# The spread of a gathered group's sums to lanes: two rounded products in place of one in full precision

## The edit

The sums are copied out of the bank in the rounded format (`mid`), and VectorE subtracts that copy from the bank into a second tile (`rest`). The spread is a product of the ones-and-zeros matrix, now in the rounded format too, with `mid` and a second with `rest`, added up in the same bank. The semaphore `s_mid` counts two steps per group. The tiles lie at the same addresses as before, declared in the new type; `rest` is new.

```diff
@@ build
-                step_w=sb("step_w", [P, STEPS], F32, g), step_off=sb("step_off", [P, STEPS], I32, g),
+                step_w=sb("step_w", [P, STEPS], F32, g), off_at=here(), step_off=sb("step_off", [P, STEPS], I32, g),
@@ convolutions
-        place = d["place"][:, 0:2 * P].bitcast(F32).rearrange("p (k n) -> p k n", k=2)
...
-                         mid=c["step_off"][:, 256:256 + 2 * D].bitcast(F32).rearrange("p (k d) -> p k d", k=2), spread=place,
+                         mid=nc.alloc_sbuf_tensor_at("mid_h", [P, 2, D], F32R, offset=c["off_at"] + 4 * 256),
+                         rest=sb("rest_h", [P, 2, D], F32R, own), spread=nc.alloc_sbuf_tensor_at("spread_h", [P, 2, P], F32R, offset=c["place_at"]),
@@ layers_hybrid, TensorE, lanes(l, h)
                 if m >= 1:
-                    pe.wait_ge(d["s_mid"], m)
+                    pe.wait_ge(d["s_mid"], 2 * m)
@@ layers_hybrid, TensorE, spread(l, h)
-                pe.wait_ge(d["s_mid"], m + 1)
+                pe.wait_ge(d["s_mid"], 2 * (m + 1))
                 if m >= 1:
                     pe.wait_ge(r["s_add"], 2 * (EG + m))
-                pe.matmul(gathered_lanes(), d["spread"][0:k, m % 2, :], d["mid"][0:k, m % 2, :],
-                          start=True, stop=True).then_inc(d["s_spread"], 1)
+                pe.matmul(gathered_lanes(), d["spread"][0:k, m % 2, :], d["mid"][0:k, m % 2, :], start=True, stop=False)
+                pe.matmul(gathered_lanes(), d["spread"][0:k, m % 2, :], d["rest"][0:k, m % 2, :],
+                          start=False, stop=True).then_inc(d["s_spread"], 1)
@@ layers_hybrid, VectorE, kept(l, h)
                 v.tensor_scalar(d["spread"][:, m % 2, :], c["lane"][:, :], c["target"][:, x:x + 1], None, ALU.is_equal)
                 v.tensor_copy(d["mid"][0:k, m % 2, :], gathered_sums(0, k)).then_inc(d["s_mid"], 1)
+                v.wait_ge(d["s_mid"], 2 * m + 1)
+                v.tensor_tensor(d["rest"][0:k, m % 2, :], gathered_sums(0, k), d["mid"][0:k, m % 2, :].bitcast(F32),
+                                ALU.subtract).then_inc(d["s_mid"], 1)
```

## The computation

```python
n = x.shape[0]
row, col, norm = _gcn_norm(edge_index, n, x.dtype)
for i in range(N_LAYERS):                      # 3
    h = x @ W[i]
    msg = h[row] * norm[:, None]
    h = jax.ops.segment_sum(msg, col, num_segments=n) + b[i]
    mu = jnp.mean(h, axis=-1, keepdims=True)
    var = jnp.mean((h - mu) ** 2, axis=-1, keepdims=True)
    h = (h - mu) * jax.lax.rsqrt(var + LN_EPS) * gamma[i] + beta[i]
    x = jax.nn.relu(h)
```

## Baseline

| | |
|---|---|
| median of 3 runs | 3756.32 us (3753.6 to 3761.97) |
| the profiled execution | 3759.3 us, its span 3756.4 us |
| TensorE (PE) busy | 3107.6 us, 83% |
| weight loads (PEld) | 2428.3 us, 65% |
| VectorE (DVE) busy | 1718.7 us, 46% |
| ScalarE (ACT) busy | 1487.3 us, 40% |
| GpSimd (POOL) busy | 2546.5 us, 68% |
| spread, L3101 | first at 2047.3 us, last at 3585.7 us |

### Its profile

The page is one execution under the profiler, slowest core; times in us unless marked ns, Lnnn a source line. Parts: engine busy times, 40 slices in busy tenths (PEclk is TensorE's granted clock), DMA queues, the critical chain, the costliest instruction groups (busy, mean ns, idle before and its releaser), DMA issues. The chain is left out here.

```text
span 3756.4 us, 46820 instructions
## 1 busy us (share of the span) xinstructions
PE 3107.6 (83%) x15077; PEld 2428.3 (65%) x15077; DVE 1718.7 (46%) x5139; ACT 1487.3 (40%) x2884; POOL 2546.5 (68%) x2604
## 2 busy tenths in 40 slices
PE   2666666666658999999966999989999899999869
PEld 1455445455547888888855777767666576666548
DVE  5356656534462111111155344444343457777853
ACT  3333333343333222222234555555444555656510
POOL 6777777777774767776756777757777667777700
PEclk7788888888879999999988999999999999999979
DMA  7444444444423655666565555555555555555543
GB/s 210 141 130 140 130 129 136 132 130 138 125 90 123 203 202 206 217 216 203 202 224 167 166 166 166 165 154 157 163 164 161 165 163 166 164 166 170 156 167 116
DMA packets 396968, 609.31 MB, mean 162 GB/s; under 512 B 81647, under 2 KB 295318, under 8 KB 395942
## 3 DMA queue, kind: packets, MB, share of 16 engines
q1 hardware_dynamic: 274182, 317.02, 26.1%
q0 software_dynamic: 115808, 279.40, 25.3%
q10 hardware_dynamic: 6720, 9.74, 0.8%
HBM read 509.58 MB, written 96.33 MB: 161 GB/s over the span
## 5 line engine op out<-in xcount | busy, mean ns | idle before, releaser
L3032 POOL DMA_INDIRECT rows_h<-table,step_src x1138 | 1119.0, 983 | 440.5 <-issue 351.3
L3073 PE MATMUL bank_g<-rows_hl,counts_h 128*128 128x512 f32 x3773 | 1008.9, 413 | 8.1 <-ACT counts_h L3236 7.9
L981 POOL DMA_INDIRECT rows_r<-table,step_src x782 | 751.9, 962 | 240.0 <-issue 239.0
L3073 PEld LDWEIGHTS bank_g<-rows_hl,counts_h 128*128 128x128 f32 x3773 | 708.7, 189 | 182.2 <-issue 19.9
L1012 PE MATMUL bank_r<-rows_r,hots_r 128*128 128x257 f32 x1564 | 508.0, 473 | 357.6 <-ACT rows_r L994 315.7
L1012 PEld LDWEIGHTS bank_r<-rows_r,hots_r 128*128 128x128 f32 x1564 | 342.5, 233 | 487.1 <-ACT rows_r L994 238.4
L3236 ACT ACTIVATE counts_h<-piece_h 128x896 fp32r<-128x896 uint8 x539 | 507.6, 948 | 305.5 <-PE bank_g L3073 303.3
L994 ACT ACTIVATE rows_r<-rows_r,step_w 128x256 f32<-128x256 f32 x782 | 333.3, 497 | 624.7 <-DMA rows_r<-table,step_src 624.7
L1902 POOL DMA_INDIRECT kept_A<-one_d,place_d x424 | 422.0, 995 | 127.4 <-issue 126.8
L1982 ACT ACTIVATE h_e<-pH_e,prm_e 128x256 f32<-128x256 f32 (+1 forms) x456 | 165.1, 473 | 585.1 <-PE pH_e L2008 585.1
L2008 PE MATMUL pH_e<-xe_e,w_e 128*128 128x256 f32 (+1 forms) x1824 | 384.4, 364 | 2.3 <-DVE xe_e L1959 2.3
(11 more groups left out here) (397 smaller groups left out, 3862.6 us busy)
## 6 DMA issues: line engine op xcount, KB each, us to landing
w_e<-in_L_ffn_W SPq DMA_DIRECT2D x114, 1024.0 KB, 5.5
piece_h<-kept_A SPq DMA_DIRECT2D x539, 112.0 KB
kept_A<-zero_r SPq DMA_DIRECT2D x189, 112.0 KB
rows_h<-table,step_src POOLq DMA_INDIRECT x1138
table<-ACC SPq DMA_DIRECT2D x51, 256.0 KB
kept_sw<-vec_g SPq DMA_DIRECT2D x49, 256.0 KB, 2.5
rows_r<-table,step_src POOLq DMA_INDIRECT x782, 2.8
b_e<-in_L_ffn_b SPq DMA_DIRECT2D x57, 128.0 KB, 6.1
```

What stands on the lines that cost most here:

```text
L981: nc.gpsimd.indirect_dma_start(out=r["rows"][:, x, 0:D], out_offset=None, in_=r["table"][:, :], in_offset=bass.IndirectOffsetOnAxis(ap=c[" ...
L3032: nc.gpsimd.indirect_dma_start(out=d["rows"][:, x, :], out_offset=None, in_=tables[l - 1][:, :], in_offset=bass.IndirectOffsetOnAxis(ap=c[ ...
L3073: mm = pe.matmul(sums, d["counts"][:, n % CV, u, :], both.both(ORDER[j] * PC + u), start=(opens and i >= RINGED[l]), stop=(j == PT - 1 and ...
```

## Timing with the edit

Change in run time: +0.14%.

The changed kernel takes 3761.1 us (median of 20 runs, 3755.06 to 3767.93) against 3754.31 us before (20 runs, 3748.64 to 3765.22): ratio 1.0014, 95% interval 1.0008 to 1.0021, which is 3 to 8 us slower. I had forecast 3748 us.

What follows compares the result with a forecast made beforehand. The prediction took TensorE to bound the first pass, gathers the second, and a mixture the third. Gains of 8 us, 1 or 2 us and about nothing, less longer last waits, summed to about 8 us less: 3748 us, between 3738 and 3764.

Steps and rivals of the forecast that it cites:

- TensorE's saving: Spread of each of 143 groups: two rounded products cost about 0.24 us for 0.42 us, saving 0.18 us, 26 us in all.
- The first pass: First pass over the second graph, 45 groups: TensorE is busy without a gap, so shorter spreads gain 8 us.
- The second pass: Second pass over the second graph: GpSimd's gathers pace it, so shorter spreads gain only 1 or 2 us.
- The wait of each pass's last spread: End of each pass over the second graph: the last spread waits half a microsecond longer.
- The third pass: Third pass over the second graph, mixed in its bounds: would gain 3 us and lose about as much to VectorE.
- 81% busy: VectorE's busy share at 3400 to 3500 us, in the third pass, read from the profile before the change.
- The forecast's risk: Third pass: VectorE delays the node chain and the bank's release, 53 times about 0.4 us; 3770 us, slower given 0.18.
- The slower case: Third pass: VectorE's delays, 53 times about 0.4 us, make the kernel take 3770 us; slower by over 0.2% given 0.18.

Runs made afterwards that it cites:

- the products alone: The changed kernel with VectorE's subtraction left out in all passes, the second rounded product reading the copied sums again: 3741.89 us, ratio 0.9966.

## Looking back

### Why the prediction was wrong

The cause of the outcome: in the third pass VectorE's time is on the path that paces the pass, and the change puts 53 subtractions there. With them left out in that pass alone the kernel took 3738.95 us (0.9962 of the time before); with them it takes 1.0014. That difference, 0.0052 of 3755 us, is 19.5 us for 53 operations, 0.37 us each. Beside spreads in full precision the same 53 subtractions cost 0.0033, 12.4 us: a kernel with the subtraction in all passes and the old spread took 3766.25 us (1.0033), and its first two passes were as long as before to 2 us. On VectorE they take 27 us in either kernel (from the start of the copy to that of the addition, 66.0 us for 39.0 in 52 groups).

- **TensorE's saving, put at 0.18 us a spread: right.** A row of 27 dense products behind a spread went from 6.62 to 6.44 us. The two costs it was the difference of were both low: a recorded half in full precision was put at 0.211 us, a mean over two shapes, and takes 0.228 us at 256 columns, so a spread cost 0.46 us and not 0.42. The page "FP8 and Floating Point Precision" of the Trainium skill says under "TensorE Precision Notes" that true FP32 takes four passes through the array. The trace agrees: such a half of 256 columns takes as long as a rounded product of 512 columns (0.228 and 0.232 us), and there are two halves.
- **The first pass, put at 8 us: right.** It is bound by TensorE and went from 498.9 to 490.5 us; the five other kernels with rounded products there show 490.6 to 492.4 us.
- **The second pass, put at 1 or 2 us because the gathers pace it: about right, and not known better.** It took 489.2 us before, and with the changed form 483.0 to 489.2 us in five kernels; with the products alone 488.3. Both early passes together are measured by the kernel that has the new form in them alone and the old one in the third: 0.9978, 8.3 us less.
- **The wait of each pass's last spread, put at half a microsecond more: low.** In the third pass it is 4.79 us where it was 3.67, 1.1 us more. The lengths of the passes above have it in them.
- **The third pass, put at nothing (3 us gained and about as much lost): this step failed.** The kernel with the new form in the third pass as well takes 1.0014 and the one with the old form there 0.9978: the form costs 13.5 us in that pass. The term that was mis-sized is VectorE's: put at about 3 us, it measured 19.5 us beside the rounded products and 12.4 us beside the old spread. What the rounded products alone gain in that pass was put at 3 us and may be more: without the subtraction there the kernel took 0.9962, with the old form there 0.9978, some 6 us, but the intervals (0.995 to 0.9974, 0.9969 to 0.9987) overlap. I read "81% busy" as a fifth of the time free to hide 24 us of subtractions. But the list of VectorE is fixed, and its idle time lies where it waits for the lane products (67.0 us of that pass before) or for ScalarE (28.1 us), not where others wait for it.
- **How the delay travels**, read from the traces. In the same piece of the program in both traces VectorE runs gapless; the subtraction pushes the softmax's subtraction back by 0.45 us, on top of 1.06 us by which VectorE was already later behind the lane products; ScalarE's exponential waits for it, the copy of turned rows that TensorE needs (`step_w`) stands behind the exponential in ScalarE's list, and TensorE stands at the logits' products until the copy is there: 4.09 us for 2.38. Over the pass ScalarE waits 125.8 us for VectorE ahead of exponentials (2994 to 3585 us) instead of 104.3 (3010 to 3585 us before), TensorE waits 38.8 us for the copy instead of 25.5, and the gathers behind it 30.5 us for TensorE instead of 17.0.
- **Not the bank.** The forecast's risk named the release of the sums' bank beside the nodes' steps. An operation of the same size that reads only SBUF, whose result nobody reads and whose end nobody waits for, was added to the old form in the third pass: 1.0016 for 0.9978, 0.0038 of the time, where the real subtraction beside the old spread cost 0.0033. VectorE's time alone is enough; holding the bank adds nothing that shows.
- **Not the rounded products.** With them and without the subtraction the third pass took 573.9 us and 566.5 us (two kernels), against 574.9 before. Nor a lower clock with them: from 3010 to 3568 us the granted clock was 0.98 before, 0.96 in the changed kernel, and 0.96 too in the one with the pass of 573.9 us.
- **The slower case was named with its mechanism**: VectorE delays the nodes' steps by 0.4 us in each of 53 groups, 21 us in all, and with some 8 us of gain taken off the kernel takes 3770 us. The loss was near that size (19.5 us); the kernel took 3761.1 us as the rounded products gained in the third pass too, and as the kernel before had a median of 3754.3 us and not 3756.3. I had given slower by over 0.2% a chance of 0.18, when the timeline of the third pass could have shown a loss there as likely. That the time lies within my 3738 to 3764 us is luck: the range was wide, and the sum named a gain.

In the first two passes 90 subtractions cost nothing that can be measured, beyond the 0.0013 that each ratio is uncertain by: the kernels with rounded products and no subtraction at all (0.9966) and with it in the first two passes only (0.9962) agree. There VectorE waits for others most of the time, 125.9 us for the lane products in the first pass alone, and the wait shrank to 116.6 us.

A second such unread operation per group (1.0036) cost half of what the first did (7.5 and 14.3 us), and the traces show why: it took 12.5 us of VectorE's time where the first took 27. In both steps between 0.5 and 0.6 of VectorE's added time reached the end; with the rounded products it was 0.7 (19.5 of 27.0 us). What stays open is which groups let the rest go by.

### What to carry to other kernels

When work moves from one engine to another, ask of each stage whether the receiving engine's next results are waited for there; a busy share under 100% does not answer that. A short timeline does: where the receiver runs without gaps ahead of an operation that another engine stands waiting for, the moved time counts, in full as the upper bound (here 12 to 20 us of 27 came out), and where it waits for others itself, next to nothing does. Take the moved time from start to start, with the wait for a semaphore ahead of it. The page "VectorE: DVE Perf Modes" of the Trainium skill advises under "Rules for kernel authors" to keep the number of VectorE operations small rather than that of semaphores, and the traces agree on the number of operations: one of 256 columns more moved everything behind it by 0.45 us. On the semaphore they differ: the subtraction, which waits for the copy's, starts 0.44 us behind the copy (3116.40 to 3116.84 us), an operation that waits for none 0.33 us (3132.51 to 3132.84 us), so the wait costs 0.11 us. A change can be right in two stages and wrong in a third; here the new form in the first two passes and the old one in the third took 0.9978 of the time.

### What the runs showed of the hardware

Reading the bank (0.42 us) and reading SBUF only (0.42 us) made no difference to a subtraction of 256 columns on VectorE, which I had not expected. The unread operation's rows in the third pass, VectorE's timeline, beside the real subtraction's 0.42 us at 3116.84 us above:

```profile
3124.63 0.42 DVE L3327 COPY mid_f<-bank_g 128x256 f32<-128x256 f32 x1
3125.09 0.42 DVE L3330 TENSOR_TENSOR rest_h<-mid_f 128x256 fp32r<-128x256 f32 x1
```

An operation of VectorE of 256 columns that waits for the semaphore of the one just ahead starts 0.44 to 0.46 us behind it; without that wait it starts 0.33 to 0.34 us behind, before the 0.42 us of the one ahead are over. And the gap ahead of an addition that stands behind loads of registers on VectorE is not fixed: from the copy to the addition it took 1.04 us with no operation in between but `hot_h`, 1.69 us in most such groups with one more, and 1.69 us with two more.
